# Graph attention on one core: the heads' epilogue moves from GpSimd to VectorE, the second mask is made for two units at once, TensorE's loop holds one step

## What was changed

The scaling, joining, inverting, normalising, ELU and residual addition of a head leave GpSimd for VectorE, which does them at fixed places between the masks of the next step; GpSimd only issues the loads and stores of rows. The handling of rows without neighbours becomes a fill once per block. One instruction makes the below masks of two units (1,024 words). The compare ring has 8 slots. TensorE does the above products of two units, then their below products. VectorE's three groups are written out in each step, and TensorE's loop over the steps has a body of one step instead of two.

```diff
+    CR = 8
-            def pair(s, g, k):
+            def above_mask(s, g, k):
...
+                dve.wait_ge(b_used, now + 1)
...
+            def below_masks(s, g, k):
+                now = UG * (G * s + g) + k
+
+                dve.wait_ge(c_used, PD0 - RING + now + 2)
...
                 nc.vector.scalar_tensor_tensor(
-                    out=c32[:, slot, :], in0=cmp32[:, slot, :], scalar=-1, in1=adjacency,
-                    op0=ALU.bitwise_xor, op1=ALU.bitwise_and).then_inc(c_ready, 1)
+                    out=c32[:, slot:slot + 2, :].rearrange("p a n -> p (a n)"),
+                    in0=cmp32[:, at:at + 2, :].rearrange("p a n -> p (a n)"), scalar=-1,
+                    in1=adj_t32[:, bass.ds(half * NU + UG * g + k, 2), :].rearrange("p a n -> p (a n)"),
+                    op0=ALU.bitwise_xor, op1=ALU.bitwise_and).then_inc(c_ready, 2)
...
+            def scale_sums(n):
...
+                nc.vector.tensor_tensor(flat, flat, by[:, :, None].broadcast_to([P, 2 * BT, FE]), ALU.mult).then_inc(
+                    att_steps, 1)
+            def join_sums(n):
...
+                nc.vector.tensor_tensor(wsum, sums[:, :, 0, :], sums[:, :, 1, :], ALU.add).then_inc(att_steps, 1)
...
+            def normalise(n):
...
+                nc.vector.tensor_tensor(att, wsum[:, :, 0:F], inverse[:, :, None].broadcast_to([P, BT, F]),
+                                        ALU.mult).then_inc(att_ready, 1)
+            def add_head(n):
+
+                dve.wait_ge(exp_ready, n + 1)
+                nc.vector.tensor_scalar(attexp, attexp, 1.0, -1.0, ALU.min, ALU.add).then_inc(elu_steps, 1)
...
+                nc.vector.scalar_tensor_tensor(out=att, in0=att, scalar=0.0, in1=attexp, op0=ALU.max,
+                                               op1=ALU.add).then_inc(elu_steps, 1)
...
+                nc.vector.tensor_tensor(cols, cols, att, ALU.add).then_inc(head_added, 1)
+            def fill_lonely(b):
...
+            def group(s, g, masks, before=None, after=None, filled=None):
+                compare(s, g, 1)
+                above_mask(s, g, 0)
+                above_mask(s, g, 1)
+                below_masks(s, g, 0)
+                if before is not None:
+                    take_sums(before)
...
+                group(s, 0, masks, before=s - 1 if before else None)
+                group(s, 1, masks)
+                group(s, 2, masks, after=s - 1 if before else None, filled=b)
...
+                def pair(g, k):
                     if k % CH == 0:
...
+                    for i in range(2):
+                        above_of(g, k + i)
                         for e in range(2):
                             for t in range(BT):
-                                last = products(k, e, t, False, False)
...
+                                last = add(k + i, e, t, 0)
+                        last.then_inc(b_used, 1)
+                    below_of(g, k)
+                    for i in range(2):
...
+                                last = add(k + i, e, t, 1)
+                    last.then_inc(c_used, 2)
...
-            with pe.Fori(0, NS // 2) as i:
-                for odd in range(2):
-                    step(2 * i + odd)
+            with pe.Fori(0, NS) as s:
+                step(s)
```

More of the change, by code:

```diff
@@ L99, in gat_kernel @@
         assert ring_at <= AT_BYTES // 2 + 2 * (NU - 3) * H * FE * 4
-        cmp8, _ = carve(arena, ring_at, (RING, BN, 2), u8, 1)
-        cmps, _ = carve(arena, ring_at, (RING, BN, 2), i8, 1)
-        cmp32, ring_at = carve(arena, ring_at, (RING, BN // 2), i32, 4)
+        cmp8, _ = carve(arena, ring_at, (CR, BN, 2), u8, 1)
+        cmps, _ = carve(arena, ring_at, (CR, BN, 2), i8, 1)
+        cmp32, ring_at = carve(arena, ring_at, (CR, BN // 2), i32, 4)
         b8, _ = carve(arena, ring_at, (RING, BN, 2), f8, 1)
@@ L119, in gat_kernel @@
         coef = sb("coef", [P, H, NT, 2], f32)
-        h_sum = sb("h_sum", [P, H, FE], f32)
+        lonely = sb("lonely", [P, HF], f32)
         em = sb("em", [P, NT, H], f32)
@@ L147, in gat_kernel @@
         s1t_sb, at = carve(scratch, at, (H, P), f32, 4)
+        lonely_exp, at = carve(scratch, at, (HF,), f32, 4)
         assert at <= ones_at
@@ L172, in gat_kernel @@
         m2p, m2, h_bound, cscale = (small[:, 24 + 8 * i:32 + 8 * i] for i in range(4))
-        bank = [ctx.enter_context(nc.psum_tensor(f"bank{i}", [P, 512], f32)) for i in range(8)]
+        psum = ctx.enter_context(nc.psum_tensor("psum", [P, 8 * 512], f32))
+        bank = [psum[:, 512 * i:512 * (i + 1)] for i in range(8)]
         HALF = 2 * FE
@@ L514, in gat_kernel @@
             sums_psum = sem2("sums_psum")
+            mean_ready = sem2("mean_ready")
+            mean_exp = sem2("mean_exp")
             steps2 = sem2("steps2")
@@ L563, in _ @@
                                      bias=zero_col[:, 0:1]).then_inc(exps, 1)
+                act.wait_ge(mean_ready, 1)
+                nc.scalar.activation(lonely_exp, lonely[:, :], ACT.Exp, bias=zero_col[:, 0:1]).then_inc(mean_exp, 1)
             @block.vector
@@ L606, in _ @@
                 dve.wait_ge(sums_psum, 1)
-                nc.vector.memset(h_sum[:, :, F:FE], float(N))
-                nc.vector.tensor_copy(h_sum[:, :, 0:F], bank[0][:, :].rearrange("p (h f) -> p h f", f=F))
+                nc.vector.tensor_scalar(lonely[:, :], bank[0][:, :], 1.0 / N, None, ALU.mult).then_inc(mean_ready, 1)
+                dve.wait_ge(mean_exp, 1)
+                step(nc.vector.tensor_scalar(lonely_exp, lonely_exp, 1.0, -1.0, ALU.min, ALU.add))
+                nc.vector.scalar_tensor_tensor(out=lonely[:, :], in0=lonely[:, :], scalar=0.0, in1=lonely_exp,
+                                               op0=ALU.max, op1=ALU.add)
         s1_ready = sem("s1_ready")
@@ L746, in gat_kernel @@
         c_ready = sem("c_ready")
-        pair_done = sem("pair_done")
+        b_used = sem("b_used")
+        c_used = sem("c_used")
         banks_done = sem("banks_done")
         sums_ready = sem("sums_ready")
-        sums_taken = sem("sums_taken")
-        wsum_ready = sem("wsum_ready")
-        inverse_ready = sem("inverse_ready")
+        att_steps = sem("att_steps")
         att_ready = sem("att_ready")
         exp_ready = sem("exp_ready")
-        pool_steps = sem("pool_steps")
+        elu_steps = sem("elu_steps")
+        head_added = sem("head_added")
+        rows_filled = sem("rows_filled")
         res_loaded = sem("res_loaded")
@@ L763, in gat_kernel @@
         DVE_CMP = (1, 4, 7)
[L764 to L767, removed]
         ACT_N = 2 * UG - len(DVE_CMP)
+        assert UG % CR == 0 and CR % RING == 0 and RING % 2 == 0
         def act_count(k):
@@ L781, in next_s1 @@
                 def next_s1():
[L783 removed]
+                    sp.wait_ge(c_ready, CR + NU * s)
                     sp.wait_ge(s1_ready, 16 * (s + 1))
@@ L841, in exponent, with step @@
                 act.wait_ge(att_ready, n)
-                nc.scalar.activation(attexp, attneg, ACT.Exp, bias=zero_col[:, 0:1]).then_inc(exp_ready, 1)
-            def step(s):
+                nc.scalar.activation(attexp, att, ACT.Exp, bias=zero_col[:, 0:1]).then_inc(exp_ready, 1)
+            def step(s, before):
                 act.wait_ge(s1_ready, 16 * (s + 1))
-                with act.Fori(0, G) as g:
+                with act.Fori(0, G - 1) as g:
                     for k in range(UG):
                         compare(s, g, k)
-            step(0)
+                if before:
+                    exponent(s)
+                for k in range(UG):
+                    compare(s, G - 1, k)
+            step(0, False)
             with act.Fori(1, NS) as s:
-                step(s)
-                exponent(s)
+                step(s, True)
             exponent(NS)
@@ L857, in _ @@
         def _(dve):
-            nc.vector.sem_inc(c_ready, RING)
+            nc.vector.sem_inc(c_ready, CR)
             nc.vector.sem_inc(mask_ready, NAC)
@@ L895, in take_sums @@
+            def take_sums(n):
                 for t in range(BT):
                     if t < BT - 1:
-                        dve.wait_ge(banks_done, (BT - 1) * (s - 1) + t + 1)
+                        dve.wait_ge(banks_done, (BT - 1) * n + t + 1)
                     else:
-                        dve.wait_ge(pair_done, PD0 + NU * s)
+                        dve.wait_ge(c_used, PD0 + NU * (n + 1))
                     nc.vector.tensor_reduce(sums[:, t], bank[t][:, 0:2 * HALF].rearrange(
                         "p (x l f) -> p x f l", x=2, l=2), AX.X, ALU.add).then_inc(sums_ready, 1)
-            def invert(n):
-                dve.wait_ge(wsum_ready, n)
-                nc.vector.reciprocal(inverse, wsum[:, :, F]).then_inc(inverse_ready, 1)
+            def scale_sums(n):
+                by = coef[:, bass.ds(n & (H - 1), 1), bass.ds(BT * block_of(n), BT), :].rearrange(
+                    "p a t x -> p (a t x)")
+                dve.wait_ge(sums_ready, 8 + 8 * (n + 1))
```

(229 more changed lines are left out.)

26 lines of the change are left out of this document (10 added, 16 removed).

## The computation

```python
h = jnp.maximum(_layernorm(x, axis=-1), 0.0)
h = jnp.einsum('ni,hif->hnf', h, W)
s1 = jnp.einsum('hnf,hf->hn', h, a1)
s2 = jnp.einsum('hnf,hf->hn', h, a2)
scores = jax.nn.leaky_relu(s1[:, :, None] + s2[:, None, :], negative_slope=0.2)
scores = jnp.where(adj[None] > 0, scores, -9e15)
att = jax.nn.softmax(scores, axis=-1)
out = jnp.einsum('hnm,hmf->hnf', att, h)
out = jnp.transpose(out, (1, 0, 2)).reshape(N, 8 * 64)
return x + jax.nn.elu(out)
```

## Baseline

| quantity | before |
|---|---|
| median time | 2960.44 us |
| span of the profiled execution | 2959.3 us |
| busy VectorE (DVE) | 2622.8 us, 89% |
| busy TensorE matmul (PE) | 2475.4 us, 84% |
| busy TensorE weight load (PEld) | 2343.5 us, 79% |
| busy ScalarE (ACT) | 2156.8 us, 73% |
| busy GpSimd (POOL) | 943.0 us, 32% |
| mean granted TensorE clock | 0.933 of full |

### Profiler output for the unedited kernel

How to read it: one execution, slowest core, us unless ns; L and a number is a source line. 1 busy time by engine, 2 the same in 40 slices (tenths; PEclk the granted TensorE clock), 3 DMA queues, 4 the chain that set the end, 5 groups by cost and what they waited for, 6 DMA issues and landing times.

```text
span 2959.3 us, 103476 instructions
## 1 busy us (share of the span) xinstructions
PE 2475.4 (84%) x37842; PEld 2343.5 (79%) x37842; DVE 2622.8 (89%) x3772; ACT 2156.8 (73%) x2126; POOL 943.0 (32%) x622
## 2 busy tenths in 40 slices
PE   7995009889888988988988899898898889998995
PEld 4553009889888988988988899898888889988995
DVE  4444979999999999999999999999999999999996
ACT  3332348878788787877878877787787878888884
POOL 1222742232324323233232332323233232332324
PEclk9998559999999999999999999999999999999998
DMA  5554575554547545556554664555565554333222
GB/s 167 188 185 123 180 220 177 153 146 143 152 143 216 141 145 150 154 169 173 143 152 143 163 192 142 155 153 148 140 210 147 147 152 113 110 96 89 67 76 64
DMA packets 389992, 438.44 MB, mean 148 GB/s; under 512 B 164720, under 2 KB 337136, under 8 KB 389616
## 3 DMA queue, kind: packets, MB, share of 16 engines
q1 hardware_dynamic: 382704, 407.22, 47.8%
q0 software_dynamic: 6912, 25.17, 2.3%
HBM read 356.25 MB, written 38.34 MB: 133 GB/s over the span
## 4 chain that ended last, share of the span: by engine, by line
PE 47%; DVE 24%; issue 11%; DVEq 4%; ACT 2%; DMA 1%; POOL 0%; ACTq 0%; SPq 0%; POOLq 0%
PE bank L960 47%; DVE arena L882 6%; DVE arena L888 5%; DVE arena L867 5%; DVE arena L901 3%; ACT arena L835 2%; DVEq L882 2%; DVE scratch L648 2%; DVE mask L200 1%; DVE scratch L682 1%; DMA arena<-parts_dram 1%; DVE adj_bytes L648 1%; DVEq L867 0%; DVEq L879 0%; DMA arena<-s1t_dram 0%
## 5 line engine op out<-in xcount | busy, mean ns | idle before, releaser
L960 PE MATMUL bank<-arena 128*128 128x130 f16 x36864 | 2230.2, 223 | 429.3 <-DVE arena L888 279.7
L960 PEld LDWEIGHTS bank<-arena 128*128 128x128 fp8e5 x36864 | 2204.8, 99 | 456.1 <-issue 455.7
L835 ACT ACTIVATE arena<-arena,neg_s 128x1024 int8 (+1 forms) x1872 | 1986.7, 1140 | 492.8 <-DVE arena L888 477.6
L882 DVE SCALAR_TENSOR_TENSOR arena<-arena,pattern 128x512 int32<-128x512 int32 x1152 | 961.2, 834 | 136.3 <-PE bank L960 116.5
L888 DVE SCALAR_TENSOR_TENSOR arena<-arena 128x512 int32<-128x512 int32 x1152 | 896.1, 778 | 0.0
L867 DVE TENSOR_SCALAR arena<-arena,neg_s 128x1024 uint8 (+1 forms) x432 | 442.0, 1023 | 0.0
L1055 POOL TENSOR_TENSOR scratch<-scratch 128x512 f32<-128x512 f32 x48 | 82.2, 1712 | 900.0 <-ACT scratch L842 899.9
L1020 POOL TENSOR_TENSOR arena<-arena,coef 128x1040 f32<-128x1040 f32 x48 | 134.6, 2804 | 453.3 <-DVE arena L901 453.3
L484 PE MATMUL bank<-scratch 128*128 128x512 f32 x384 | 209.9, 638 | 0.0
L200 DVE TENSOR_SCALAR mask<-adj_bytes 128x1024 int32 (+1 forms) x285 | 192.2, 692 | 2.7 <-DMA adj_bytes<-in_adj 1.0
L1046 POOL TENSOR_TENSOR scratch<-scratch 128x512 f32<-128x512 f32 x48 | 69.0, 1437 | 339.4 <-DVE scratch L907 339.4
(11 more groups left out here) (76 smaller groups left out, 739.9 us busy)
## 6 DMA issues: line engine op xcount, KB each, us to landing
arena<-parts_dram SPq DMA_DIRECT2D x288, 520.0 KB, 3.8
adj_bytes<-in_adj SPq DMA_DIRECT2D x285, 512.0 KB, 5.0
arena<-s1t_dram SPq DMA_DIRECT2D x48, 512.0 KB, 4.1
parts_dram<-scratch SPq DMA_DIRECT2D x16, 1040.0 KB, 4.8
scratch<-in_x SPq DMA_DIRECT2D x24, 512.0 KB, 5.3
scratch<-in_x POOLq DMA_DIRECT2D x24, 512.0 KB, 6.8
out<-scratch POOLq DMA_DIRECT2D x24, 512.0 KB, 5.6
parts_dram<-adj_bytes SPq DMA_DIRECT2D x8, 1040.0 KB, 4.8
```

Source lines behind the costliest of these rows:

```text
L835: nc.scalar.activation(cmps[:, k % RING, :, e], s1b[:, bass.ds(s & 1, 1), :].rearrange("p a n -> p (a n)"), ACT.Sign, bias=neg_s2[:, bass. ...
L882: nc.vector.scalar_tensor_tensor(out=b32[:, slot, :], in0=cmp32[:, slot, :], scalar=pattern32[:, bass.ds((UG * g + k) * H + (s & (H - 1)), ...
L960: last = nc.tensor.matmul(bank[t][:, which * HALF:(which + 1) * HALF], of[:, k % RING, t * P:(t + 1) * P, e], parts[:, k // CH, k % CH, e, ...
```

## On the chip

Change in run time: -7.0%.

The changed kernel takes 2750.59 us (median of four, 2747.92 to 2753.18) against 2957.28 us for the kernel before, measured beside it: ratio 0.9305, 95% interval 0.9286 to 0.9323, about 207 us less. The prediction was 2998 us, and slower.

What follows compares the result with a forecast made beforehand. The prediction took TensorE's step with a jump, about 53 us against a mean of 52.2, as the bound: +0.8 us x 48, about 40 us, less some 4 us at the end, giving 2998 us, range 2880 to 3060.

Steps and rivals of the forecast that it cites:

- the 5.68 us gap comes 48 times instead of 24: TensorE's loop jump: with one step per pass, the 5.68 us of "issue" comes at every step, 48 times, not 24.
- The step with a jump is then every step: TensorE's steps: each takes 3.9 us closing, 5.7 gap and 43 to 43.5 of matmuls, against a mean of 52.2.
- about 53 us: TensorE's time for each step of the changed kernel, against a mean of 52.2 us: +0.8 us x 48.
- about 48 us: VectorE's work a step: about 43 us undisturbed, 5 to 6 us added, under 1 us given back by pairing.
- no longer the limit: VectorE, at about 48 us a step, would stop setting the step; TensorE's step of about 53 us would.
- The gaps that the prediction feared from VectorE's longer loop body: VectorE's loop: its longer body could get gaps of its own, beside TensorE's, and add a little.
- GpSimd's contention: VectorE slowed while GpSimd works: a first mask of 0.74 us takes 2.42; undisturbed, old work is about 43 us a step.
- Eight slots free ScalarE, which does not bind: Compare ring: eight slots give ScalarE room, but ScalarE does not limit the kernel; no gain was priced.
- The way to the other side: TensorE's gap is mostly a wait from GpSimd's contention; VectorE's 48 us bounds everything, about 2790 us; faster had 0.28.

## Looking back

### Why the prediction was wrong

**The main cause of the gain is that two limits fell together: TensorE's code is no longer loaded again, and GpSimd no longer slows VectorE.** With the loop body of two steps put back alone, the changed kernel took 140 us more; with GpSimd work put back beside it, 349 us more. Median times in us of the four combinations (the right column has the paired masks, TensorE's new order and the eight slots as well; the kernel before is given as measured beside the experiments):

| TensorE's loop body | epilogue on GpSimd | epilogue on VectorE |
|---|---|---|
| two steps | 2955.87 | 2891.08 |
| one step | 2893.42 | 2750.59 |

The loop alone gives 62 us, everything else alone 65 us, both together 205 us. In the kernel before, steps set by VectorE (51.15 us) alternated with steps set by TensorE and its gap (53.65 us); each half of the change uncovers the other limit. Two such steps, 104.8 us before, take 102.3 us with the loop alone, 99.9 with everything else alone and 93.8 with both. How much of the right column is the end of GpSimd's contention alone was not measured: with the below masks made singly the changed kernel lost 32 us, with four compare slots 82.

**The step that failed: "the 5.68 us gap comes 48 times instead of 24".** The prediction saw rightly that the 5.68 us at every second step belonged to TensorE's loop, and priced it as the cost of a jump. It is the cost of a body that does not stay loaded. A body of two steps is 2 x 768 matmuls and as many weight loads, 3,072 instructions (waits and counters left out). With it the instruction queue moved 5.93 MB and the gap was there, on the kernel before and on the changed one alike. With one step, 1,536 instructions, both kernels moved 0.16 MB, and the opening began 0.24 to 0.27 us after the closing. So writing one step to a pass took the gap from 24 to none. The page of the kernel before shows the sign, 362 packets on the instruction queue, which the prediction leaves out.

The Trainium skill, "Runtime: NRT & Kernel Launch", section "Instruction fetch mechanics", gives TensorE's instruction memory as 2,048 instructions filled in 16 KiB blocks. The traces agree: 1,536 stay and 3,072 do not, and 5.93 MB in 362 packets are 16.4 KB each. The same section holds that a taken branch stalls unless its target lies in a window of two pages and that there is no cache to profit from; here the body of 1,536 instructions jumped back without a gap, and the measurement decides.

**"The step with a jump is then every step", at "about 53 us", followed from the failed step.** Without the gap TensorE needs 44.0 us a step (the last steps run at 768 matmuls in 43.7 us and a 0.3 us pause), and VectorE's 46.7 us set the step. The 9 us between 53 and 44.0 are not the pause alone: in the kernel before, after TensorE had stood still for 5.68 us, its granted clock was 0.50 of full (the lower level, 1.2 GHz) from 1592.87 to 1597.00 us, and the 704 matmuls behind the gap took 43.51 us, where the changed kernel does 704 in 40.08 us at full clock. Added up, the prediction's own terms give 2960 + 40 - 4 = 2996 us and not 2998; nothing hangs on it.

**VectorE's "about 48 us" was nearly right, its "no longer the limit" was not.** The added operations take 5.6 us a step in the trace (1.24 + 0.69 + 0.53 + 0.69 + 0.42 + 0.69 + 0.69, and 5.39 / 8 for the fill), forecast as 5 to 6; VectorE was busy 46.42 us in a step of 47.09. Pairing the below masks gives back 0.9 us a step (without it the kernel took 2782.43 us, 32 more), as forecast. The gaps that the prediction feared from VectorE's longer loop body did not come: from 500 to 2700 us it stood 2.1 us in "issue".

**A term that the prediction does not have: the end of a block.** There the fill holds VectorE for 5.39 us in one step, and in the next VectorE waits 5.86 us for a transposed mask; three steps around it take 152.7 to 155.2 us instead of 140.1. From 500 to 2700 us the fills are 26.9 us and these waits 32.6 us. In the kernel before GpSimd did the fill, and VectorE had no such wait from 500 to 2900 us. Why the mask comes later than VectorE needs it was not tried.

**GpSimd's contention was seen, and sized about right.** The prediction put VectorE's undisturbed work at 43 us of a step of 51.15, which leaves some 8 us to GpSimd. With as much GpSimd work put beside the changed kernel, on tiles nobody else uses, it took 3099.34 us: 8.0 us more in a step of 46.7, all of it busy time of VectorE. So moving 5.6 us of work onto the busiest engine freed, by this estimate, about 8 us of it. The Trainium skill, "GPSIMD Engine Reference", section "Key points", says that GpSimd shares its SBUF interfaces with VectorE and contends with its two-input instructions and its two-port modes. The trace agrees for the masks, which read two tensors: two took 3.08 instead of 1.41 us. A compare, which reads one, took 1.60 us instead of 0.75, and no run shows in which mode it ran.

**"Eight slots free ScalarE, which does not bind" was wrong.** In the kernel before, ScalarE indeed did not bind with its four slots: VectorE waited 0.8 us for compares from 500 to 2900 us. With four slots the changed kernel took 2832.62 us, 82 more, and VectorE waited 71.3 us for compares. ScalarE is busy 41.8 us of a step and never the longest. By its waits (346 us for free slots, against 270 with eight) it is held while VectorE does the epilogue, and with room for only two pairs it is not far enough ahead afterwards.

**The way to the other side had nearly the right time for half a reason, which is luck.** If the gap were a wait that GpSimd's contention causes, the prediction said, VectorE's 48 us a step bound everything and the time was "about 2790 us". VectorE does bind, but the gap returns without GpSimd's epilogue when the loop body has two steps (2891.08 us).

**What stays open.** How long a body may be between 1,536 and 3,072 instructions was not tried, and the move of the epilogue was not separated from TensorE's new order of above and below products.

### What to carry to other kernels

A gap of "issue" at a loop's jump is no fixed price of the jump: look at the instruction queue's megabytes (here 5.93 against 0.16), and if code is loaded again at each pass, shorten the body, even where that means more jumps. Work on GpSimd beside a full VectorE is not free: price it by what it adds to VectorE's instructions (here about 8 us a step), and compare that with what VectorE would need for the work itself (5.6 us). When two limits alternate, removing either can show less than half of what both give (here 62 and 65 of 205 us).

### What the runs showed of the hardware that was not expected

A TensorE loop body of 1,536 instructions jumps back with no visible cost (0.24 to 0.27 us from the closing to the opening). One of 3,072 loses 5.3 to 5.7 us at the jumps shown, runs the first matmuls behind the gap at a lower granted clock (0.50 of full for 4.1 us before the change), and moves 5.77 MB more of code in 24 passes. An engine that is busy 41.8 of 47.1 us still cost 82 us when its ring was halved from eight slots to four.
